# Expert outputs scattered into sums over tokens by an adding DMA, in place of 96 gathers behind the experts, with fewer table loads

## The chip, the core and the metric

The kernel runs on one core of a Trainium2 chip. The core has five engines with instruction queues of their own: TensorE (PE; weight loads are shown as PEld), VectorE (DVE), ScalarE (ACT), GpSimd (POOL) and SyncE (SP), which only issues DMAs here. 16 DMA engines serve all queues. The metric is the time of one execution on the device, in microseconds. The kernel before was timed at 1826.67 us (median of three runs, 1822.92 to 1840.09).

## The reference

The input is 2048 tokens of 512 numbers (4 sequences of 512). All weights are float32. In short:

```python
x = x + attn(layernorm(x))      # rmsnorm, W_in 512->2x1024, causal conv of 4 taps, silu gates, W_out; then rmsnorm and a ReLU MLP 512->2048->512
x = x + ffn(layernorm(x))
# ffn: 16 experts, top 6 of each token, and a shared expert for all tokens
probs = softmax(xf @ gate_w.T);  idx = top_k(probs + gate_b, 6);  c = probs at idx, 0 elsewhere
y = sum over e of c[:, e] * ((silu(xf @ w1[e].T + b1[e]) * (xf @ w3[e].T + b3[e])) @ w2[e].T + b2[e])     # hidden 352
z = (silu(xf @ ws1.T + bs1) * (xf @ ws3.T + bs3)) @ ws2.T + bs2                                         # hidden 704
```

Each token's result needs the outputs of its six experts, times their weights, in one sum. The output's biases b2 are added in another place (through a matmul with the weights), in both kernels.

## The kernel before

Every matmul is made of three float16 passes (high x high, high x low, low x high). The order of the work is laid down by `plan()`: a list of steps that every engine walks, each taking its part. `units` are the dense pieces of work: 16 + 16 units of the mixer, 32 of the MLP, 12 of the shared expert that run ahead of the experts and 12 behind them, each for one block of 512 tokens. In the MLP layer SP loads the experts' weights in pieces, ScalarE and VectorE split them into high and low halves, and SP stores them to `e_split`; `load_w` and `store_piece` issue these DMAs in the order of the steps.

**Routing.** When a block of the MLP is done, its rows go to `f_rows` in HBM, the gate picks six experts for each token, and `places` gives each pick its place among those of its expert. GpSimd writes the token's number to that place of `token_at` with 96 indirect DMAs (line 551). `slot_table` cuts each expert's tokens into slots of 128 rows: 111 slots, the most there can be. The table `slot_row` holds for each slot its column of tokens, the number of experts that must have been loaded, and the buffer of its weights (three buffers, EBUFS). With this case's inputs four experts have 16 slots, one 13, and eleven have 1 to 6; the last eight slots are empty. The experts with few tokens are numbers 2 to 10, in slots 32 to 53, and 12 and 13.

**A slot s** goes like this. GpSimd copies its column of token numbers and gathers the 128 rows (`gather`, lines 560 to 571), as soon as the rows of slot s-2 have been turned, since there are two row buffers. ScalarE issues the turn, a transposing DMA (`slot_rows`, line 843), in its own slot s-2, behind the silu of that slot. TensorE does the two up matmul groups (`slot_up`, line 691) and behind them the down group of slot s-2 (`slot_down`, line 705). VectorE first does the sums of slot s-3 (`slot_sums`, line 1271: from PSUM to `yout`, which has two halves), then the gate bias of slot s (line 1249), and the rest of its hidden rows; a second transposing DMA turns these (line 868). ScalarE stores the output of slot s-3 to `y_rows` (`store_slot`, line 860), and the half of `yout` is free for slot s-1 when this has landed (`y_stored`). Loops over four slots (`Fori`) run all this; the numbers of a slot come out of `slot_row` by table loads into registers: on TensorE four for each slot (`slot_buffer`, line 675, and `slot_loads`, line 679, in both `slot_up` and `slot_down`), on VectorE two, on GpSimd one.

**The tail.** `out_rows` has worked out, for each pick, in which row of `y_rows` its output lies. GpSimd gathers 128 such rows at a time, 96 times (line 591), into four buffers, and VectorE adds each, times its weight, to `acc` (`add_output`, line 1293). Beside that run the last 12 shared units. SP stores `acc`.

## Time and profile before

| | us |
|---|---|
| median of three runs | 1826.67 |
| profiled execution | 1827.34 |
| its span in the profile | 1825.6 |
| TensorE busy | 1494.8 (82%) |
| VectorE busy | 906.9 (50%) |
| ScalarE busy | 464.6 (25%) |
| GpSimd busy | 336.0 (18%) |
| mean granted TensorE clock, share of full | 0.944 |

Busy shares are means over stages that have different limits, so they say little here. The chain that ended last is 44% TensorE, 19% VectorE, 16% DMA and 9% "issue", time in which the engine waited for nothing that the profile shows. The DMA engines moved 293 MB. Group numbers of rows, below, are those that the prediction names. In a row of a group, "idle" is the time just before its instructions and the arrow tells what ended it; PEldq is TensorE's sequencer, ACTq ScalarE's.

### The profile page before, as it was taken

How to read it: one execution, taken by the hardware profiler on the slowest of the kernel's cores; microseconds unless marked ns; L12 is line 12 of the kernel's file. 1: busy time of each engine (PE TensorE's matmuls, PEld its weight loads, DVE VectorE, ACT ScalarE, POOL GpSimd, SP SyncE). 2: the span in 40 equal slices, each digit the busy share in tenths (PEclk: the TensorE clock that was granted, in tenths of full speed). 3: DMA queues.
4: the chain of work that ended last, by engine and by line, in shares of the span. 5: the costliest groups of instructions: out<-in, count | busy, mean ns of one | idle time of the engine just before them, and what ended most of it. 6: DMA issues, size and time to landing. Idle time of an engine off the chain costs nothing.

```text
span 1825.6 us, 27334 instructions
## 1 busy us (share of the span) xinstructions
PE 1494.8 (82%) x7579; PEld 735.1 (40%) x7580; DVE 906.9 (50%) x1691; ACT 464.6 (25%) x665; POOL 336.0 (18%) x430
## 2 busy tenths in 40 slices
PE   4789999989998759788788887886888888888873
PEld 2334444443343324333444443443444444444331
DVE  6766677555545546466343343432343344345565
ACT  4654455333324333321111111110111111111110
POOL 0000000000000051464111111110111211114665
PEclk9899999999999879898899999997999999999987
DMA  4211000578775864223867669999858756556557
GB/s 146 74 41 47 24 24 25 180 244 288 241 243 195 252 156 136 64 47 129 218 150 187 155 153 254 260 211 229 212 147 216 185 144 148 139 146 168 159 162 230
DMA packets 312422, 293.47 MB, mean 161 GB/s; under 512 B 236276, under 2 KB 237812, under 8 KB 311336
## 3 DMA queue, kind: packets, MB, share of 16 engines
q1 hardware_dynamic: 53736, 153.81, 25.6%
q10 hardware_dynamic: 238896, 84.25, 21.9%
q0 software_dynamic: 19728, 54.59, 11.2%
q8 instruction: 37, 0.61, 0.1%
q14 instruction: 25, 0.20, 0.0%
HBM read 161.79 MB, written 75.68 MB: 130 GB/s over the span
## 4 chain that ended last, share of the span: by engine, by line
PE 44%; DVE 19%; DMA 16%; issue 9%; ACT 7%; ACTq 2%; POOL 1%; SPq 1%; POOLq 0%; DVEq 0%
PE ring L691 20%; PE downs L705 11%; PE ring L604 8%; PE downs L615 5%; DMA staged<-w_moe 5%; DMA moe<-rows 3%; DMA rows<-y_rows,out_i 3%; DVE tmp L1055 3%; DVE moe L1010 2%; DVE acc L1349 2%; ACTq L909 2%; DMA rows<-f_rows,tokens_now 2%; DVE weights L1010 2%; POOL rows L591 1%; ACT moe L820 1%
## 5 line engine op out<-in xcount | busy, mean ns | idle before, releaser
L691 PE MATMUL ring<-weights,moe 128*128 x2664 | 425.5, 317 | 122.3 <-issue 108.5
L604 PE MATMUL ring<-xt,weights 128*128 128x512 f16 x2048 | 477.9, 386 | 15.6 <-DVE h L1062 9.2
L615 PE MATMUL downs<-weights,hidden 128*128 128x512 f16 x1408 | 351.8, 401 | 86.9 <-DVE acc L1349 54.8
L691 PEld LDWEIGHTS ring<-weights,moe 128*128 128x128 f16 x2664 | 257.9, 99 | 304.3 <-issue 173.9
L604 PEld LDWEIGHTS ring<-xt,weights 128*128 128x128 f16 x2048 | 202.4, 99 | 264.9 <-issue 18.2
L705 PE MATMUL downs<-weights,hidden 128*128 x999 | 239.4, 386 | 20.3 <-DMA weights<-e_split 8.7
L615 PEld LDWEIGHTS downs<-weights,hidden 128*128 128x128 f16 x1408 | 142.0, 102 | 277.0 <-issue 91.2
L551 POOL DMA_INDIRECT token_at<-token_no,table_i x96 | 101.4, 1057 | 739.4 <-DVE table_i L1163 711.4
L1249 DVE SCALAR_TENSOR_TENSOR sil<-ring,staged 128x352 f32<-128x352 f32 x111 | 58.2, 524 | 220.1 <-PE ring L691 210.6
L848 ACT ACTIVATE sil<-sil 128x352 f32<-128x352 f32 x111 | 55.1, 497 | 437.0 <-DVE sil L1249 404.6
L705 PEld LDWEIGHTS downs<-weights,hidden 128*128 128x128 f16 x999 | 98.0, 99 | 137.7 <-issue 53.5
L1010 DVE SCALAR_TENSOR_TENSOR moe<-staged,moe 128x1088 f16<-128x1088 f32 (+1 forms) x70 | 87.2, 1260 | 100.2 <-ACT moe L820 100.1
L568 POOL DMA_INDIRECT rows<-f_rows,tokens_now x111 | 110.0, 991 | 90.2 <-POOL tokens_now L565 87.1
L565 POOL COPY tokens_now<-tokens 128x1 int32 x111 | 20.2, 182 | 570.7 <-DMA moe<-rows 566.0
L1254 DVE SCALAR_TENSOR_TENSOR h<-ring,staged 128x352 f32<-128x352 f32 x111 | 58.1, 524 | 129.7 <-PE ring L691 129.7
L1263 DVE TENSOR_TENSOR xpad<-h,xpad 128x352 f16<-128x352 f32 x111 | 58.3, 525 | 122.6 <-ACT xpad L855 122.6
L855 ACT ACTIVATE xpad<-h 128x352 f16<-128x352 f32 x111 | 55.1, 497 | 251.1 <-DVE h L1258 184.0
L591 POOL DMA_INDIRECT rows<-y_rows,out_i x96 | 101.3, 1055 | 72.6 <-DVE acc L1293 38.4
L820 ACT ACTIVATE moe<-staged 128x1088 f16<-128x1088 f32 (+1 forms) x70 | 75.2, 1084 | 147.1 <-DMA staged<-w_moe 131.9
L1293 DVE SCALAR_TENSOR_TENSOR acc<-rows,weight_k,acc 128x512 f32<-128x512 f32 x96 | 69.3, 748 | 48.9 <-DMA rows<-y_rows,out_i 48.6
L1055 DVE SCALAR_TENSOR_TENSOR tmp<-xpad,convp,tmp 128x512 f32<-128x512 f32 x96 | 72.1, 751 | 28.7 <-ACT tmp L931 26.3
L1334 DVE SCALAR_TENSOR_TENSOR hidden<-ring,hidden 128x1024 f16<-128x1024 f32 x32 | 39.1, 1221 | 82.7 <-ACT hidden L946 82.6
(172 smaller groups left out, 897.2 us busy)
## 6 DMA issues: line engine op xcount, KB each, us to landing
staged<-w_moe SPq DMA_DIRECT2D x64, 544.0 KB, 5.1
e_split<-moe SPq DMA_DIRECT2D x64, 544.0 KB, 3.5
y_rows<-rows ACTq DMA_DIRECT2D x111, 256.0 KB, 2.3
weights<-e_split SPq DMA_DIRECT2D x16, 1408.0 KB, 8.7
weights<-e_split SPq DMA_DIRECT2D x16, 768.0 KB
rows<-x SPq DMA_DIRECT2D x8, 1024.0 KB, 5.3
staged<-w_mlp SPq DMA_DIRECT2D x8, 1024.0 KB, 5.4
staged<-w_mix SPq DMA_DIRECT2D x8, 768.0 KB, 4.3
```

What stands on the lines that cost most here:

```text
L551: pool.indirect_dma_start(token_at, bass.IndirectOffsetOnAxis(ap=table_i[:, b, t, k:k + 1].bitcast(U32), axis=0), token_no[:, b * NT + t:b ...
L568: pool.indirect_dma_start(xrow[:, par, :], None, f_rows, bass.IndirectOffsetOnAxis(ap=tokens_now[:, par:par + 1].bitcast(U32), axis=0)).th ...
L591: pool.indirect_dma_start(got(n), None, y_rows[0:FIRST_SLOTS[k] * SLOT, :], bass.IndirectOffsetOnAxis(ap=out_i[:, b, t, k:k + 1].bitcast(U ...
L604: mm = pe.matmul(ring[:, 2 * slot + m, :], w_of(pw, w0, P), rows_t(px, k), start=(k == 0 and n == 0), stop=(k == KD - 1 and n == 2))
L615: mm = pe.matmul(downs[:, t, :], hidden[:, hslot, ph, c, t * P:(t + 1) * P], w_of(pw, UP + c * D, D), start=(first and c == 0 and n == 0), ...
L691: mm = pe.matmul(ring[:, i % 2 * 2 + m, 0:HE], xs[:, i % RING, px * KD + k, :], expert(j, (2 * k + m) * HE, HE, pw), start=(k == 0 and n = ...
L705: mm = pe.matmul(downs[:, i % 2, :], hid[i % RING][:, ph * 3 + c, :], expert(j, EUP + c * D, D, pw), start=(c == 0 and n == 0), stop=(c == ...
L820: act.activation(dst, staged[:, i % 2, 0:cols], ACT.Copy, scale=WS).then_inc(w_high, 1)
L1010: dve.scalar_tensor_tensor(out=low, in0=staged[:, i % 2, 0:cols], scalar=WS, in1=high, op0=ALU.mult, op1=ALU.subtract).then_inc(w_ready, 1)
L1055: ins = dve.scalar_tensor_tensor(out=tmp[:, u % 2, :], in0=xpad[:, u % 2, tap:tap + TB], scalar=convp[:, cc, tap:tap + 1], in1=tmp[:, u % ...
L1263: dve.tensor_tensor(hrow[:, i % 2, HP:HP + HE], un, hrow[:, i % 2, 0:HE], ALU.subtract).then_inc(r_hid, 1)
L1293: dve.scalar_tensor_tensor(out=acc[:, b, t, :], in0=got(n), scalar=weight_k[:, b, t, k:k + 1], in1=acc[:, b, t, :], op0=ALU.mult, op1=ALU. ...
```

## The change

The output of a slot is no longer stored by ScalarE in rows of its own. VectorE multiplies it by the weight of each row's pick while it takes it out of PSUM, and GpSimd scatters it to the tokens' rows of one of two arrays in HBM, `sums_at0` and `sums_at1`, in turn, with a DMA that adds. To have weight and token together, GpSimd writes pairs (token, weight) to `place_at` in place of token numbers. Empty places point to 128 rows behind the tokens, one for each partition. The arrays are cleared by SP in the MLP layer (`clear_sums`, at the fifth unit of it). Behind the experts SP waits for all scatters and loads both sums, 1 MB at a time, and VectorE adds them (`add_sums`), four times two adds. `y_rows`, `out_rows` and the 96 gathers go.

Table loads: GpSimd now takes the waits for a slot's weights (`weights_here`) and counts them on for the others in `up_here` and `down_here`. TensorE loads one number for each slot, behind the up group, into one of four registers; VectorE loads one. GpSimd issues for slot i: gather(i), weights_here(i-1), scatter(i-7).

```diff
@@ -126,17 +124,14 @@
         steps += (down(n - 2) if n >= 2 else []) + before[n] + [("U", n)] + after[n]
     steps += down(ahead - 2) + down(ahead - 1)
 
-    tail = [("Y", N_SLOTS - 3), ("U", ahead), ("RD", N_SLOTS - 2), ("Y", N_SLOTS - 2), "adds", ("U", ahead + 1),
-            ("RD", N_SLOTS - 1), ("Y", N_SLOTS - 1), "adds"]
+    tail = [("Y", N_SLOTS - 3), ("U", ahead), ("RD", N_SLOTS - 2), ("Y", N_SLOTS - 2), ("U", ahead + 1),
+            ("RD", N_SLOTS - 1), ("Y", N_SLOTS - 1)]
     for n in range(ahead + 2, len(units)):
-        tail += down(n - 2) + [("U", n), "adds"]
-    tail += down(len(units) - 2) + ["adds"] + down(len(units) - 1)
-
-    places = [i for i, step in enumerate(tail) if step == "adds"]
...
 
-    f_rows = nc.dram_tensor("f_rows", [T, 2 * D], F16, kind="Internal").ap()
-    y_rows = nc.dram_tensor("y_rows", [N_SLOTS * SLOT, D], F32, kind="Internal").ap()
-
-    token_at = nc.dram_tensor("token_at", [E * T, 1], I32, kind="Internal").ap()
+    f_rows = nc.dram_tensor("f_rows", [T + P, 2 * D], F16, kind="Internal").ap()
+    sums_at = [nc.dram_tensor(f"sums_at{i}", [T + P, D], F32, kind="Internal").ap() for i in range(2)]
...
                 sp.dma_start(f_rows[b * TB:(b + 1) * TB, :].rearrange("(t p) d -> p t d", p=P),
                              frow.rearrange("p t h n -> p t (h n)")).then_inc(stored, 16)
+
+            def clear_sums():
+
+                sp.wait_ge(zeros_set, 1)
+                for dst in sums_at:
+                    sp.dma_start(dst[0:T, :].rearrange("(t p h) d -> t p (h d)", p=P, h=2).rearrange("t p n -> p t n"),
+                                 zeros.unsqueeze(1).to_broadcast([P, T // P // 2, 2 * D])).then_inc(zeroed, 16)
+                    sp.dma_start(dst[T:T + P, :], zeros[:, 0:D]).then_inc(zeroed, 16)
+                sp.dma_start(f_rows[T:T + P, :], zeros[:, 0:D].bitcast(F16)).then_inc(zeroed, 16)
 
             def load_table():
 
...
                 elif kind == "slots":
                     load_table()
+                elif kind == "U" and step[1] == N_MIX + 4:
+                    clear_sums()
...
                 load_expert(j)
+            for i in range(2):
+                sp.wait_ge(y_stored[i], 16 * ((N_SLOTS + 1 - i) // 2))
             for b in range(NB):
+                for i, dst in enumerate((nat, xin)):
+                    if b:
+                        sp.wait_ge(sums_used, 2 * b - 1 + i)
+                    sp.dma_start(dst, sums_at[i][b * TB:(b + 1) * TB, :].rearrange("(t p) d -> p t d", p=P)
+                                 ).then_inc(sums_loaded[i], 16)
+            for b in range(NB):
+                sp.wait_ge(sums_used, 2 * b + 2)
                 for t in range(NT):
                     sp.wait_ge(acc_added, sums(N_RUNS + b) + t + 1)
...
-            pool.dma_start(token_at.rearrange("(p q) a -> p (q a)", p=P), tokens[:]).then_inc(table_set, 16)
+            pool.iota(blank[:, :, 0], pattern=[[0, COLUMNS]], base=T, channel_multiplier=1).then_inc(pool_step, 1)
+            pool.memset(blank[:, :, 1], 0).then_inc(pool_step, 1)
...
+            pool.dma_start(place_at.rearrange("(p q) a -> p (q a)", p=P), blank.rearrange("p q a -> p (q a)")
+                           ).then_inc(table_set, 16)
+            pool.wait_ge(conv_ready, N_MIX)
+            pool.memset(zeros, 0.0).then_inc(zeros_set, 1)
...
-                            token_at, bass.IndirectOffsetOnAxis(ap=table_i[:, b, t, k:k + 1].bitcast(U32), axis=0),
-                            token_no[:, b * NT + t:b * NT + t + 1], None).then_inc(table_set, 16)
+                            place_at, bass.IndirectOffsetOnAxis(ap=table_i[:, b, t, k:k + 1].bitcast(U32), axis=0),
+                            pair_i[:, b, t, k, :], None).then_inc(table_set, 16)
...
-            def gather(s, par, free):
-
-                column = pool.value_load(slot_row[0:1, bass.ds(s * TABLE, 1)], min_val=0, max_val=E * T // P - 1)
+            def gather(s, i, free):
+
+                column = pool.value_load(slot_row[0:1, bass.ds(s * TABLE, 1)], min_val=0, max_val=COLUMNS - 1)
                 if free is not None:
-                    pool.wait_ge(x_turned[free[0]], free[1])
-                pool.tensor_copy(tokens_now[:, par:par + 1], tokens[:, bass.ds(column, 1)]).then_inc(now_ready, 1)
-                pool.wait_ge(now_ready, s + 1)
+                    pool.wait_ge(x_turned[(i - 2) % RING], free)
+                pool.tensor_copy(pair_now[:, i % PAIRS:i % PAIRS + 1, :], tokens[:, bass.ds(column, 1), :]
+                                 ).then_inc(pair_ready, 1)
+                pool.wait_ge(pair_ready, s + 1)
                 pool.sem_inc(gathering, 1)
                 pool.indirect_dma_start(
-                    xrow[:, par, :], None, f_rows,
-                    bass.IndirectOffsetOnAxis(ap=tokens_now[:, par:par + 1].bitcast(U32), axis=0)
-                    ).then_inc(rows_loaded[par], 16)
+                    xrow[:, i % 2, :], None, f_rows,
+                    bass.IndirectOffsetOnAxis(ap=pair_now[:, i % PAIRS, 0:1].bitcast(U32), axis=0)
+                    ).then_inc(rows_loaded[i % 2], 16)
+
+            def weights_here(s):
+
+                loads = pool.value_load(slot_row[0:1, bass.ds(s * TABLE + 1, 1)], min_val=1, max_val=E)
+                pool.wait_ge(e_loaded, loads * 16)
+                pool.wait_ge(b_loaded, loads * 16)
+                pool.sem_inc(up_here, 1)
+                pool.wait_ge(d_loaded, loads * 16)
+                pool.sem_inc(down_here, 1)
+
+            def scatter(s, i, free):
+
+                pool.wait_ge(r_y, s + 1)
+                if free is not None:
+                    pool.wait_ge(y_stored[i % 2], free)
+                pool.sem_inc(scattering, 1)
+                pool.indirect_dma_start(
+                    sums_at[i % 2], bass.IndirectOffsetOnAxis(ap=pair_now[:, i % PAIRS, 0:1].bitcast(U32), axis=0),
+                    yout[:, i % 2, :], None, compute_op=ALU.add).then_inc(y_stored[i % 2], 16)
+
+            def one_scatter(s):
+
+                scatter(s, s, 16 * (s // 2) if s >= 2 else None)
...
+            pool.wait_ge(zeroed, 16 * 5)
             for s in range(FIRST):
-                gather(s, s % 2, turned(s - 2) if s >= 2 else None)
-            with pool.Fori(0, LOOPED // RING) as t:
-                for i in range(FIRST, FIRST + RING):
-                    which, least = turned(i - 2)
-                    gather(t * RING + i, i % 2, (which, t * 16 + least))
-            for s in range(FIRST + LOOPED, N_SLOTS):
-                gather(s, s % 2, turned(s - 2))
...
-            for n in range(NB * NT * TOP):
-                k, b, t = got_tile(n)
-                if n % (NB * NT) == 0:
-
-                    for i in range(2):
-                        pool.wait_ge(y_stored[i], 16 * ((FIRST_SLOTS[k] + 1 - i) // 2))
-                if n >= ROWBUFS:
-                    pool.wait_ge(got_used, n - ROWBUFS + 1)
-                pool.indirect_dma_start(
-                    got(n), None, y_rows[0:FIRST_SLOTS[k] * SLOT, :],
-                    bass.IndirectOffsetOnAxis(ap=out_i[:, b, t, k:k + 1].bitcast(U32), axis=0)
-                    ).then_inc(got_loaded[n % ROWBUFS], 16)
+                gather(s, s, turned(s - 2)[1] if s >= 2 else None)
+                if s >= 1:
+                    weights_here(s - 1)
+            with pool.Fori(0, PAIRED // PAIRS) as t:
+                for i in range(FIRST, FIRST + PAIRS):
+                    gather(t * PAIRS + i, i, t * (PAIRS * 16 // RING) + turned(i - 2)[1])
+                    weights_here(t * PAIRS + (i - 1))
+                    scatter(t * PAIRS + (i - LAG), i - LAG, t * (PAIRS * 8) + 16 * ((i - LAG) // 2))
+            for s in range(FIRST + PAIRED, N_SLOTS + LAG):
+                if s < N_SLOTS:
+                    gather(s, s, turned(s - 2)[1])
+                if s - 1 < N_SLOTS:
+                    weights_here(s - 1)
+                one_scatter(s - LAG)
 
...
-
-                return pe.value_load(slot_row[0:1, bass.ds(s * TABLE + 2, 1)], min_val=0, max_val=EBUFS - 1)
-
-            def slot_loads(s):
-
-                return pe.value_load(slot_row[0:1, bass.ds(s * TABLE + 1, 1)], min_val=1, max_val=E)
+            slot_buffer = [pe.alloc_register(f"slot_buffer{i}") for i in range(RING)]
+
+            def load_buffer(s, i):
+
+                pe.load(slot_buffer[i % RING], slot_row[0:1, bass.ds(s * TABLE + 2, 1)])
+
+            def buffer_of(i):
+
+                return pe.snap(slot_buffer[i % RING], min_val=0, max_val=EBUFS - 1)
 
             def slot_up(s, i, x_landed, free):
 
-                j, loads = slot_buffer(s), slot_loads(s)
-                pe.wait_ge(e_loaded, loads * 16)
+                j = buffer_of(i)
+                pe.wait_ge(up_here, s + 1)
                 pe.wait_ge(x_turned[i % RING], x_landed)
                 if free is not None:
                     pe.wait_ge(r_un, free)
...
@@ -695,8 +736,8 @@
 
             def slot_down(s, i, h_landed, free):
 
-                j, loads = slot_buffer(s), slot_loads(s)
-                pe.wait_ge(d_loaded, loads * 16)
+                j = buffer_of(i)
+                pe.wait_ge(down_here, s + 1)
...
                 slot_up(s, s, turned(s)[1], s - 1 if s >= 2 else None)
+                if s + 1 < N_SLOTS:
+                    load_buffer(s + 1, s + 1)
                 if s >= 2:
                     one_down(s - 2)
...
-            def store_slot(s, i):
-
-                act.wait_ge(r_y, s + 1)
-                act.dma_start(y_rows[bass.ds(s * SLOT, SLOT), :], yout[:, i % 2, :]).then_inc(y_stored[i % 2], 16)
-
             def turn_hidden(s, i, free):
 
                 act.wait_ge(r_hid, s + 1)
...
                 if free is not None:
                     dve.wait_ge(y_stored[i % 2], free)
-                dve.tensor_scalar(yout[:, i % 2, :], downs[:, i % 2, :], 1 / WS, None, ALU.mult).then_inc(r_y, 1)
+                dve.wait_ge(pair_ready, s + 1)
+                dve.tensor_scalar(yout[:, i % 2, :], downs[:, i % 2, :], pair_now[:, i % PAIRS, 1:2].bitcast(F32), 1 / WS,
...
 
-            def add_output(n):
+            def add_sums(b):
 
                 nonlocal adds
-                k, b, t = got_tile(n)
-                dve.wait_ge(got_loaded[n % ROWBUFS], 16 * (n // ROWBUFS + 1))
-                if k:
-                    dve.wait_ge(got_used, n - NB * NT + 1)
-                dve.scalar_tensor_tensor(out=acc[:, b, t, :], in0=got(n), scalar=weight_k[:, b, t, k:k + 1],
-                                         in1=acc[:, b, t, :], op0=ALU.mult, op1=ALU.add).then_inc(got_used, 1)
-                adds = n + 1
+                for i, src in enumerate((nat, xin)):
+                    dve.wait_ge(sums_loaded[i], 16 * (b + 1))
+                    if i:
+                        dve.wait_ge(sums_used, adds)
+                    dve.tensor_tensor(acc[:, b], acc[:, b], src, ALU.add).then_inc(sums_used, 1)
+                    adds += 1
 
```

TensorE, in the loop over the slots. Before, ahead of the ups of a slot (behind the downs of another):

```order
L705 MATMUL downs<-weights,hidden 128x512 x2
L675 ISA
L675 TENSOR_LOAD slot_row
L675 ISA x2
L679 ISA
L679 TENSOR_LOAD slot_row
L679 ISA x2
L684 REGISTER_ALU
L685 REGISTER_ALU [waits e_loaded]
L691 ISA [waits r_un,x_turned0]
L691 MATMUL ring<-weights,moe 128x352
```

The same place now:

```order
L746 MATMUL downs<-weights,hidden 128x512 x2
L720 ISA
L726 REGISTER_ALU [waits up_here]
L728 REGISTER_ALU [waits x_turned0]
L732 ISA [waits r_un]
L732 MATMUL ring<-weights,moe 128x352
```

Both loads are gone from here; the one that is left stands between ups and downs. GpSimd, one slot of its loop before:

```order
L562 TENSOR_LOAD slot_row
L562 ISA x2
L565 ISA [waits x_turned2]
L565 COPY tokens_now<-tokens 128x1
L566 REGISTER_ALU
L568 DMA rows<-f_rows,tokens_now 128x1024 [waits now_ready]
```

and now:

```order
L581 TENSOR_LOAD slot_row
L581 ISA x2
L584 ISA [waits x_turned2]
L584 COPY pair_now<-rows 128x2
L586 REGISTER_ALU
L588 DMA rows<-f_rows,pair_now 128x1024 [waits pair_ready]
L595 ISA
L595 TENSOR_LOAD slot_row
L595 ISA x2
L596 REGISTER_ALU
L604 REGISTER_ALU [waits e_loaded,b_loaded,d_loaded]
L608 DMA sums_at1<-rows,pair_now 2176x512 [waits r_y,y_stored1]
```

The scatter of slot i-7 and the waits for the weights of slot i-1 stand between two gathers. VectorE's sums of a slot wait for `y_stored` as they did, but this now counts scatters:

```order
L1292 TENSOR_SCALAR rows<-downs,pair_now 128x512 [waits pair_ready,y_stored1,r_dn]
L1264 ISA
L1264 TENSOR_LOAD slot_row
L1264 ISA x2
L1267 REGISTER_ALU
L1269 ISA [waits r_gate,up_here]
L1269 SCALAR_TENSOR_TENSOR sil<-ring,staged 128x352
```

Before, this piece had a second table load (line 1243 and line 1244) ahead of the gate bias of the slot.

## Rows read from the trace of the kernel before

**Rows 1.** Busy time by stretch: span, each engine busy (instructions), TensorE clock, DMA share, GB/s.

```profile
871.44:1094.29 222.85, 182.91 (x1040) 100.52 (x1038) 86.82 (x160) 31.78 (x64) 38.04 (x66) 0.98 0.69 173
1094.29:1300.27 205.98, 155.31 (x825) 82.23 (x826) 66.93 (x123) 24.33 (x49) 28.61 (x48) 0.93 1.01 240
1663.86:1825.60 161.74, 108.05 (x460) 46.30 (x458) 96.78 (x140) 16.07 (x25) 94.82 (x90) 0.84 0.62 183
```

**Rows 2.** Chain of waits, one quiet slot: start, length (us), what.

```profile
1606.81 3.75 PE ring L691 x24
1610.56 1.94 PE downs L705 x9
1612.50 1.17 issue
```

**Rows 3.** Two source lines in TensorE's sequencer (min/median/max ns), and a wait.

```profile
L675 PEldq TENSOR_LOAD <-slot_row x222: 297/314/892, 868.2 to 1674.1; - x111
...
L679 PEldq TENSOR_LOAD <-slot_row x222: 294/309/967, 869.5 to 1674.7; - x111
...
PE ring L691 <- issue: 108.5, 99, 10.5
```

**Rows 4.** DMA issues in the crowded slots, 1094 to 1300 us: count, us to landing (median).

```profile
rows<-f_rows,tokens_now POOLq DMA_INDIRECT x24, 7.2
```

**Rows 5.** Lines from 1664 us on, and the last row of the timeline.

```profile
L591 POOL DMA_INDIRECT rows<-y_rows,out_i x90 | 94.8, 1054 | 57.3 <-DVE acc L1293 38.4 <-issue 18.9
L1293 DVE SCALAR_TENSOR_TENSOR acc<-rows,weight_k,acc 128x512 f32<-128x512 f32 x94 | 67.9, 748 | 48.9 <-DMA rows<-y_rows,out_i 48.6
...
1820.44 2.48 DVE L1349 SCALAR_TENSOR_TENSOR acc<-downs,acc 128x512 f32<-128x512 f32 x4
```

**Rows 6.** Chain in the dense layers; the add of x; the load of x.

```profile
161.63 5.18 PE ring L604 x24
169.41 5.18 PE ring L604 x24
...
L1317 DVE TENSOR_TENSOR acc<-acc,rows 128x2048 f32<-128x2048 f32 x4 | 9.1, 2280 | 0.0
...
rows<-x SPq DMA_DIRECT2D x8, 1024.0 KB, 5.3
```

**Rows 7.** Timeline of one quiet slot: start, length, engine, line, out<-in [idle before].

```profile
1602.30 0.53 DVE L1249 SCALAR_TENSOR_TENSOR sil<-ring,staged 128x352 f32<-128x352 f32 x1 [2.21 <-PE ring L691]
...
1602.96 1.25 ACTq L843 DMA_TRANSPOSE moe<-rows  x1
...
1606.16 0.18 POOL L565 COPY tokens_now<-tokens 128x1 int32 x1 [4.66 <-DMA moe<-rows]
...
1607.14 0.98 POOL L568 DMA_INDIRECT rows<-f_rows,tokens_now  x1 [0.80 <-POOL tokens_now L565]
```

**Rows 8.** Timeline after a disturbed slot, where VectorE's sums came late.

```profile
1431.86 0.68 DVE L1271 TENSOR_SCALAR rows<-downs 128x512 f32<-128x512 f32 x1
...
1433.42 0.52 DVE L1249 SCALAR_TENSOR_TENSOR sil<-ring,staged 128x352 f32<-128x352 f32 x1 [0.88 <-issue]
```

**Rows 9.** DMA view of the quiet stretch (queue's share; issues: KB, us to landing), and its window.

```profile
q0 software_dynamic: 1920, 6.29, 13.9%
...
y_rows<-rows ACTq DMA_DIRECT2D x24, 256.0 KB, 2.2
...
rows<-f_rows,tokens_now POOLq DMA_INDIRECT x24, 3.3
...
1443.37:1606.80 163.43, 138.70 (x792) 75.82 (x793) 65.56 (x120) 23.84 (x48) 27.98 (x49) 1.00 0.59 145
```

**Rows 10.** SP's queue from 360 to 440 us, and timeline: the first gather and the first turn.

```profile
q1 hardware_dynamic: 7459, 21.45, 79.2%
...
856.54 1.02 POOL L568 DMA_INDIRECT rows<-f_rows,tokens_now  x1 [0.84 <-POOL tokens_now L565]
...
866.81 1.26 ACTq L843 DMA_TRANSPOSE moe<-rows  x1
```

More of the change, by code:

```diff
@@ L41 @@
 BIAS_ROWS = 96
-ROWBUFS = 4
-FIRST_SLOTS = [min(N_SLOTS, (TOP * T + (E - TOP + k + 1) * (SLOT - 1)) // SLOT) for k in range(TOP)]
+LAG = 7
+PAIRS = 12
+COLUMNS = E * T // P + 1
 HP = 3 * P
@@ L110, in plan @@
         after[last + 6].append(("places", b))
-        after[at[MLP, 1, NB - 1, 3] + 8 + b].append(("rows", b))
     after[at[MLP, 1, NB - 1, 3] + 7].append(("slots",))
@@ L127, in plan @@
     steps += down(ahead - 2) + down(ahead - 1)
[L129 to L130 removed]
+    tail = [("Y", N_SLOTS - 3), ("U", ahead), ("RD", N_SLOTS - 2), ("Y", N_SLOTS - 2), ("U", ahead + 1),
+            ("RD", N_SLOTS - 1), ("Y", N_SLOTS - 1)]
     for n in range(ahead + 2, len(units)):
[L132 to L139 removed]
+        tail += down(n - 2) + [("U", n)]
+        if n >= ahead + 4 and n % 2 == 0:
+            tail.append(("S", (n - ahead - 4) // 2))
+    tail += down(len(units) - 2) + down(len(units) - 1)
+    assert [s[1] for s in tail if s[0] == "S"] == list(range(NB))
     return units, ahead, steps, tail
@@ L1345, in walk @@
                         if adds:
[L1346 removed]
+                            dve.wait_ge(sums_used, adds)
                         for t in range(NT):
@@ L1362, in walk @@
                         slot_table()
-                    elif kind == "rows":
-                        out_rows(step[1])
                     elif kind == "low":
```

105 lines of the change are left out of this document (43 added, 62 removed).

## The prediction

> **What bounds the kernel now.** I read four views: the busy time by stretch for the stages, the chain of waits for what sets the end in each, the timeline for one slot, and the DMA view for the queues. The dense layers and the first shared units run to 871 us, the 111 slots from there to 1663.9 us, and the tail to 1825.6 us [rows 1]. The reader should see three different limits.
>
> In the quiet stretches of the slot stage TensorE sets the pace. 24 slots take 163.4 us [rows 9], 6.81 us a slot, and the chain runs through matmuls and "issue" alone: 3.75 us of up, 1.94 us of down, 1.17 us of issue in the slot shown [rows 2]. That issue time has a visible cause. Four table loads and their register work stand in TensorE's sequencer for each slot (222 of L675 and 222 of L679 over 111 slots, medians 314 and 309 ns), two ahead of down and two ahead of up [rows 3]. Over all slots the ups waited 108.5 us in 99 places for nothing but issue [rows 3].
>
> Slots 32 to 56, from 1094.3 to 1300.3 us, are crowded. 25 slots take 206 us, 8.24 us each, at a DMA share of 1.01 [rows 1], because experts with few tokens follow one another and nine are loaded there; a gather then takes 7.2 us to land in place of 3.3 [rows 4, 9].
>
> In the tail 96 gathers go out one by one from GpSimd, two thirds of whose idle time ahead of a gather ends with VectorE's add, which waits for a gather in turn [rows 5]. TensorE is busy 108.1 of 161.7 us at a granted clock of 0.84. So the gather loop bounds the tail.
>
> **The tail.** The 96 gathers and 96 adds (748 ns each) go. Twelve shared units stay. A unit whose ups and downs follow closely takes 7.78 us (161.63 to 169.41) [rows 6]. The last up of the slots ends at 1663.86, where the tail's window begins [rows 1]; three slot downs of 1.94 are then left, 5.8 us, and 12 x 7.78 = 93.4: TensorE would be done at 1763.1. From the start of the last evacuation to the end it was 1825.6 - 1820.4 = 5.2 us [rows 5], stores included. That gives 1768.3, a **gain of 57 us**; I take 56. What is new here must hide under it: two loads of 1 MB for each block (5.3 us each by the page of the profile for rows<-x [rows 6]) and two adds of 2.28 us (the add of x, L1317, has the same shape [rows 6]). Eight of each are 42 and 18 us against 93; they may start about 20 us into the tail, when the last scatter has landed, and are asked for at units 4, 6, 8 and 10, 31 to 78 us into it. If the loads came at twice their price, the last block would be late by about 20 us, and that would show.
>
> **The slots, quiet part.** TensorE now loads one number for a slot, behind up, where the array still has work queued. With the issue gone, a slot is 3.75 + 1.94 = 5.69 us [rows 2]. That is a floor, and it would be reached only if nothing else closes a longer loop. I find one that does. The output buffer has two halves. The half that VectorE fills for slot s-3 is free for slot s-1 once its scatter has landed, and the scatter is now on GpSimd, behind gather(s+4), which waits for the turn of slot s+2, which ScalarE issues after its silu of slot s, which waits for VectorE, which does the sums first. Around once, which is two slots:
> - turn issued to landed and seen by GpSimd: 1602.96 to 1606.16, 3.2 us [rows 7]
> - copy to gather issue: 1606.16 to 1607.14, 0.98; the gather itself 0.98 [rows 7]
> - gap to the next indirect DMA, with a table load and three satisfied waits in it: 0.3 is the gap that the tail shows between gathers [rows 5], and a table load is 0.31 [rows 3]; together 0.6
> - the scatter from issue to landing: L, not in this trace
> - late sums to the next L1249: 1431.86 to 1433.42, 1.56 us, with two table loads between; with one, 1.56 - 0.31 and some register work, 1.1 us [rows 8]
> - L1249 to the turn's issue: 1602.30 to 1602.96, 0.66 [rows 7]
>
> The sum is 7.5 + L us for two slots. For **L**, the nearest rows are the gather of 256 KB at 3.3 us on the same queue and the plain store of 256 KB at 2.2 us [rows 9]. Below these nothing is likely, since the scatter must read what it adds to. Above, I have no row of this kind; the gather in the crowded stretch, at 7.2 us, is the slowest one shown of its size [rows 4]. The gather's transfer keeps the 16 engines busy for 13.9% of 163.4 us over 24, 0.95 us each; a second read of the same size adds about that, and a queue shared with the gathers some more. I take L = 5.0, which makes 12.5 us for two slots, **6.3 a slot** (ends 3.3 and 7.2: 5.69, where TensorE takes over, and 7.35). Over the 85 slots outside the crowded part, (6.81 - 6.30) x 85 = **43 us gained**.
>
> A rule bears on L. The Trainium skill (DMA: Bandwidth & Descriptors, Anatomy of one DMA) fits a GpSimd-issued DMA as 2.0 us plus bytes over 436 GB/s; as an estimate from that page 256 KB would take 2.6 us the loop would lie under TensorE's floor and the kernel would take rival A's 1701 us. The gather's row (3.3 us) speaks against it here. The same skill (Collectives: The Full Stack, The bandwidth ceiling) says that an add in a DMA needs two source reads for each write and so runs at half the rate; no run here shows it yet.
>
> **The slots, crowded part.** DMA engines are full there, so TensorE's saving is worth nothing. The store of 0.95 us at most becomes a scatter of 1.9 us, engines' time: 25 x 0.95 = 24 us more at a share of 1.0, if all of it is exposed, 0 if the wait for one expert's weights covers it. GpSimd also takes over the waits for weights and stands in them before it gathers and scatters on. I take **12 us lost**.
>
> **Ahead of the slots.** SP puts 9.2 MB of zeros (two sums of 2176 x 512 floats, and 128 rows) into its queue in the MLP layer, between piece loads. That queue moved 21.45 MB in 80 us at 79% [rows 10], so the zeros hold it for 9.2 / 21.45 x 80 x 0.79 = 27 us. Two staged pieces (each some 5 us) and about a unit of TensorE's work lie ready, so I expose **10 us**, with ends 0 and 27. Fetching the weight of each pick moves ahead of the table writes and costs VectorE no more in all; the first gather was issued at 856.5 and ScalarE turned its rows at 866.8 [rows 10]; with 3.3 us to land that leaves 7 us, in which a table write that is 3 us late hides. GpSimd's gather(2) now stands behind the first expert's down weights: **3 us**. The four out_rows steps go, beside TensorE's work: nothing.
>
> **Sum**, on the profiled execution (span 1825.6, 1827.3 with what lies around it, 0.7 above the median of 1826.7): 1827.3 + 10 + 3 - 43 + 12 - 56 = **1753 us**.
>
> **Rivals.**
> - A, TensorE takes the whole gain: L is under 3.9, the loop under 5.69. Then 1.12 x 85 = 95 in place of 43: 1701. For it speaks that a slot's DMA work is only 0.59 of its time now [rows 9]; against it that the scatter must at least be a gather, and that DMA work per time rises.
> - B, the slower one: the adding scatter is the bound. Break-even is where the slots lose what the tail brings: 56 - 13 - 12 = 31 us over 85 slots, 7.2 us a slot, L = 6.9. At L = 8 a slot is 7.8 us everywhere quiet (+85 us) and the crowded part loses 25: 1827.3 + 13 + 85 + 25 - 56 = 1894. For it: 7.2 us for a plain gather where the engines are full, and my ignorance of what an add costs; against it: in the quiet part they would be full at 0.8 at most ((0.59 x 6.81 + 0.95) / 6.3).
> - C, contention eats it: zeros 27, start 8, quiet slots 6.6 (18 gained), crowded 24 lost, tail 56: 1827.3 + 27 + 8 - 18 + 24 - 56 = 1812.
> - D, the table loads only move. GpSimd has two per slot now, VectorE one. Its own time for a slot, 0.18 + 0.79 + 0.98 + 0.3 + 1.05 and 2 x 0.45 for loads, is 4.2 us, under 5.69, so I give this no case of its own.
>
> Chances: the forecast 0.48, A 0.19, C 0.18, B 0.13, others 0.02. The **range** is 1685 (A with the zeros hidden) to 1835 (C with L near 7). Within 1% of 1826.7, which is about what can be told from no change, lies half of C and a little of the forecast's edge: 0.12. Faster 0.77, slower 0.11.
>
> **What would show it.** In the changed trace: the issue time before up near zero; DMA from issue to landing of the scatter (5.0), and VectorE's sums waiting for y's landing in most quiet slots; quiet slots of 6.3 us; TensorE without gaps from the last slot on, and the end within 105 us of it; a gap of about 10 us some units into the MLP layer. It would be wrong if the sums wait for nothing (A), if the loop is longer than 13.6 us (B), or if the crowded slots take over 230 us (C).

## The result, and the profile after

The changed kernel takes **1910.23 us** (median of four runs, 1901.96 to 1919.39). The kernel before took 1830.01 us beside it (1822.92 to 1840.09): ratio 1.0435, 95% interval 1.0353 to 1.0518, so **4.4% slower**. Forecast were 1753 us in a range of 1685 to 1835. The profiled execution took 1902.65 us with a span of 1901.0, 75.4 more than before. Runs of one kernel differ by up to 3% here, so ratios, in this section and below, use the runs within 1.5% of a kernel's fastest, while the times given are medians of all its runs.

The stages in us, by the start of TensorE's work on slots 0, 3, 32, 57 and 107, and the end of the last up of the slots:

| stretch | before | after | difference | forecast |
|---|---|---|---|---|
| ahead of the slots | 871.4 | 893.8 | +22.4 | +10 |
| slots 0 to 2 | 25.8 | 25.6 | -0.2 | +3 |
| slots 3 to 31 (29) | 197.1 | 204.1 | +7.0 | -15 |
| slots 32 to 56 (25, crowded) | 206.0 | 281.3 | +75.3 | +12 |
| slots 57 to 106 (50) | 340.4 | 367.5 | +27.1 | -26 |
| the last slots | 23.2 | 25.0 | +1.8 | -2 |
| tail | 161.7 | 103.7 | -58.0 | -56 |

The busy time by stretch of the changed kernel, to be read against [rows 1]: slots 0 to 31, the crowded ones, the rest, the tail.

```profile
893.80:1123.50 229.70, 184.98 (x1039) 104.34 (x1038) 84.28 (x154) 30.81 (x62) 84.11 (x92) 0.94 0.81 162
1123.50:1404.80 281.30, 163.91 (x827) 87.81 (x826) 68.64 (x125) 24.84 (x50) 70.35 (x76) 0.81 0.94 180
1404.80:1797.30 392.50, 318.74 (x1776) 177.66 (x1775) 149.44 (x272) 53.66 (x108) 152.04 (x157) 0.96 0.80 146
1797.30:1901.00 103.70, 99.32 (x460) 44.55 (x457) 48.89 (x55) 16.80 (x26) 6.20 (x4) 1.00 0.47 138
```

The tail is what the forecast said: TensorE is busy for 99.3 of 103.7 us. (The DMA share is the time of all packets, added up, over the time of 16 engines, so it can pass 1.) In the slots TensorE is busy 81% and the DMA share is 0.80 in the quiet part from slot 57 on, 58% and 0.94 in the crowded one. Where nothing is full, as in the quiet part, a loop of waits is to be looked for. The chain of waits from 1630 to 1648 us shows the loop (start, length, what):

```profile
1626.27 5.35 DMA sums_at<-rows,pair_now
...
1632.74 0.54 DVE sil L1269
1633.42 0.05 issue
1633.47 4.22 DMA moe<-rows
...
1637.88 0.17 POOL pair_now L584
...
1638.98 0.18 POOL rows L588
...
1640.39 5.56 DMA sums_at<-rows,pair_now
...
1647.05 0.54 DVE sil L1269
1647.78 0.05 issue
1647.83 3.68 DMA moe<-rows
```

TensorE is not in it. The adding scatter lands and lets VectorE write the output half; the gate bias of the next slot follows, and behind it the turn, the gather and the next scatter. From 1633.47 to 1647.83, 14.36 us, two slots pass. The waits of the whole run (us in total, times, longest) say the same. TensorE's waits for issue are 30 in place of 99 [rows 3], but longer, and what ended them is not shown:

```profile
ACT sil L895 <- DVE sil L1269: 606.0, 105, 23.0
DVE rows L1292 <- DMA sums_at<-rows,pair_now: 372.6, 77, 20.9
PE ring L732 <- issue: 117.0, 30, 15.4
PE ring L732 <- DMA moe<-rows: 98.1, 28, 18.1
```

### The profile page after: what moved, and what is told of

Read it like the earlier page. It is cut to its first block, busy times and chain, and to the rows that moved or that the text cites. A ratio compares the mean times of both kernels' runs of the same rounds, so it can differ in the third digit from the quotient of the medians.

```text
span 1901.0 us, 25869 instructions
## 1 busy us (share of the span) xinstructions
PE 1507.4 (79%) x7579; PEld 750.3 (39%) x7580; DVE 851.2 (45%) x1573; ACT 465.3 (24%) x665; POOL 423.5 (22%) x447
## 4 chain that ended last, share of the span: by engine, by line
DMA 37%; PE 23%; DVE 18%; issue 8%; ACT 6%; ACTq 2%; POOLq 2%; DVEq 2%; SPq 1%; POOL 1%
DMA moe<-rows 14%; DMA sums_at<-rows,pair_now 14%; PE ring L643 10%; PE downs L654 6%; DMA staged<-w_moe 5%; PE ring L732 4%; DVE tmp L1093 3%; DVE moe L1048 2%; PE downs L746 2%; ACTq L949 2%; DVE weights L1048 2%; DVE acc L1370 1%; DVE sil L1269 1%; DVEq L1264 1%; DMA staged<-w_mlp 1%
## 5 line engine op out<-in xcount | busy, mean ns | idle before, releaser
L732 PE MATMUL ring<-weights,moe 128*128 x2664 | 459.8, 334 | 217.1 <-issue 117.0
L732 PEld LDWEIGHTS ring<-weights,moe 128*128 128x128 f16 x2664 | 273.9, 104 | 410.1 <-issue 246.9
L654 PE MATMUL downs<-weights,hidden 128*128 128x512 f16 x1408 | 344.5, 395 | 70.5 <-DVE acc L1370 37.4
L1292 DVE TENSOR_SCALAR rows<-downs,pair_now 128x512 f32<-128x512 f32 x111 | 83.2, 750 | 384.0 <-DMA sums_at<-rows,pair_now 372.6
L608 POOL DMA_INDIRECT sums_at<-rows,pair_now x111 | 180.5, 1626 | 115.5 <-issue 81.5
L568 POOL DMA_INDIRECT place_at<-pair_i,table_i x96 | 103.1, 1074 | 446.3 <-DVE table_i L1202 418.2
L588 POOL DMA_INDIRECT rows<-f_rows,pair_now x111 | 114.1, 1028 | 91.1 <-POOL pair_now L584 85.1
L584 POOL COPY pair_now<-rows 128x2 int32 x111 | 34.7, 312 | 417.9 <-DMA moe<-rows 414.0
L867 ACT ACTIVATE moe<-staged 128x1088 f16<-128x1088 f32 (+1 forms) x70 | 75.3, 1085 | 176.9 <-DMA staged<-w_moe 161.5
L1278 DVE TENSOR_TENSOR h<-h,sil 128x352 f32<-128x352 f32 x111 | 58.6, 528 | 40.9 <-ACT sil L895 40.7
```

What stands on the lines that cost most here:

```text
L568: pool.indirect_dma_start(place_at, bass.IndirectOffsetOnAxis(ap=table_i[:, b, t, k:k + 1].bitcast(U32), axis=0), pair_i[:, b, t, k, :], N ...
L588: pool.indirect_dma_start(xrow[:, i % 2, :], None, f_rows, bass.IndirectOffsetOnAxis(ap=pair_now[:, i % PAIRS, 0:1].bitcast(U32), axis=0)) ...
L608: pool.indirect_dma_start(sums_at[i % 2], bass.IndirectOffsetOnAxis(ap=pair_now[:, i % PAIRS, 0:1].bitcast(U32), axis=0), yout[:, i % 2, : ...
L654: mm = pe.matmul(downs[:, t, :], hidden[:, hslot, ph, c, t * P:(t + 1) * P], w_of(pw, UP + c * D, D), start=(first and c == 0 and n == 0), ...
L732: mm = pe.matmul(ring[:, i % 2 * 2 + m, 0:HE], xs[:, i % RING, px * KD + k, :], expert(j, (2 * k + m) * HE, HE, pw), start=(k == 0 and n = ...
L867: act.activation(dst, staged[:, i % 2, 0:cols], ACT.Copy, scale=WS).then_inc(w_high, 1)
```

## Experiments

Eleven kernels ran. Theory 1: the loop through the two halves of `yout` sets the slots' pace. Theory 2: the add makes the scatter long and loads the DMA engines. Theory 3: GpSimd's new waits for the weights hold gathers and scatters back. Ratios are to the kernel before, timed beside each; experiments 6 and 7 have none. Slot times are from one profiled execution of each kernel. The quiet slots are given as two numbers, for slots 3 to 31 and 57 to 106, and the crowded ones, 32 to 56, as one sum; in the change they are 7.04, 7.35 and 281 us.

**1. The scatter ahead of the gather on GpSimd.** The loop is closed because scatter(i-7) stands behind gather(i).

```diff
                 for i in range(FIRST, FIRST + PAIRS):
+                    scatter(t * PAIRS + (i - LAG), ...)
                     gather(t * PAIRS + i, i, ...)
                     weights_here(t * PAIRS + (i - 1))
-                    scatter(t * PAIRS + (i - LAG), ...)
```

> The changed kernel with one edit: on GpSimd the scatter of slot i-7 stands ahead of the gather of slot i, not behind it and behind the waits for the weights. The same DMAs, the same table loads. Theory 1 (the loop through the half of the output buffer holds the slots): the scatter goes as soon as VectorE has its rows, some 9 us earlier, the sums stop waiting (372.6 us in the changed kernel, to under 50), ScalarE turns the rows of slot s+2 again 2.9 us behind the start of up(s) (9 to 11 now), quiet slots fall from 7.0-7.35 to 5.5-6.0 us and the crowded part from 281 to about 215 us: 1910 - 85 x 1.5 - 65 = about 1720 us. Theory 2 (what the adding DMA puts on the 16 DMA engines makes turns and gathers slow, whoever waits): the turns still take their 4.1 us and the slots stay within 0.3 us of now: 1880 or more. Theory 3 (the waits for weights on GpSimd make the crowded part long): quiet slots gain, the crowded part stays above 260 us: about 1785.

Measured: 1766.25 us, ratio 0.9691 (0.954 to 0.9841), 144 us less than the change. Quiet slots take 6.32 and 6.23 us, the crowded ones 221 us together. VectorE's wait for the scatter fell from 372.6 us to this:

```profile
DVE rows L1292 <- DMA sums_at<-rows,pair_now: 81.1, 59, 10.4
```

Same instructions, same bytes, another order in one queue. Theory 3 asked for over 260 us in the crowded slots and falls here. Theory 1 has the direction, but its numbers were too good: about 1720 us, quiet slots of 5.5 to 6.0 and under 50 us of this wait were expected.

**2. Four output buffers.** The half for slot s waits for the scatter of slot s-4, no longer s-2.

```diff
-        yout = rows[:, 0, 2:4]
+        def yout(i):
+            return rows[:, i // 2 % 2, 2 + i % 2, :]
...
-    slot_sums(t * PAIRS + (i - 3), i - 3, t * (PAIRS * 8) + 16 * ((i - 3) // 2))
+    slot_sums(t * PAIRS + (i - 3), i - 3, t * (PAIRS * 8) + 16 * ((i - 3) // 2 - 1))
```

> The changed kernel with four buffers for a slot's output rows in place of two (two of them in the half of rows that the tail's sums use later). The order on GpSimd stays. Theory 1: the sums of slot s-1 wait for the scatter of slot s-5, which went two slots earlier, so the loop is cut as well as by scatter_first: about 1720 us, within 15 of that run. Theory 2: 1880 or more. If GpSimd's own queue is what is late (gather behind scatter), this run stays slower than scatter_first by some tens of us.

Measured: 1740.09 us (1714.90 to 1766.06), ratio 0.9547 (0.9382 to 0.9713). The profiled execution was the fastest, 1714.90 us; in it quiet slots take 5.93 and 5.97 us, the crowded ones 201. No wait of VectorE for the scatter is listed any more. Expected were about 1720 us, within 15 of experiment 1; measured are 26 less than experiment 1. The windows of the three stretches show what is full now:

```profile
892.00:1089.70 197.70, 178.26 (x1040) 102.98 (x1039) 86.90 (x158) 31.52 (x64) 82.93 (x92) 0.96 0.99 189
1089.70:1290.70 201.00, 152.90 (x827) 84.90 (x825) 68.60 (x126) 25.06 (x51) 71.53 (x75) 0.90 1.08 251
1290.70:1609.40 318.70, 302.48 (x1773) 174.62 (x1774) 147.60 (x268) 53.12 (x107) 154.98 (x160) 0.98 1.06 181
```

In the last one TensorE is busy for 302.5 of 318.7 us, and the DMA share is 1.06. Theory 1 stands: opening the loop is worth 170 us by the medians.

**3. The scatter without its add** (left out is the sum over picks: a row keeps one pick's value).

```diff
-                    yout[:, i % 2, :], None, compute_op=ALU.add).then_inc(y_stored[i % 2], 16)
+                    yout[:, i % 2, :], None).then_inc(y_stored[i % 2], 16)
```

> The changed kernel with a plain scatter: the rows overwrite what is there, nothing is added, so the sums over experts are left out of the computation. Same rows, same order, same waits. It prices the add alone. Theory 1 with a cheap add: issue to landing falls from 5.1 by about 1 us, which is 0.5 us a slot: 1860 us. Theory 2 (the second read is what loads the engines): turns and gathers fall back to 3.2 and 3.5 us too, about 2.5 us in the loop, 1.2 a slot, and the crowded part gives back 50 us: about 1760. If the add costs nothing here: 1905 to 1915.

Measured: 1808.76 us (ten runs), ratio 0.9879 (0.9827 to 0.9931), 101 us less than the change. The landing fell to 3.9 us, quiet slots to 6.29 and 6.84, the crowded ones to 242 us together. VectorE still waits 320.7 us for the scatter: the loop stays closed, only shorter. The result lies between what theory 1 (1860) and theory 2 (1760) expected; the turns did not fall back to 3.2 us, as theory 2 asked (median 4.1 in this stretch). GpSimd's queue and the scatter's row, from slot 57 to the last up, the change first (packets, MB, share; issues, landing), then this kernel:

```profile
q0 software_dynamic: 11985, 27.89, 40.9%
...
sums_at<-rows,pair_now POOLq DMA_INDIRECT x55, 5.2
```

```profile
q0 software_dynamic: 8560, 28.06, 26.6%
...
sums_at<-rows,pair_now POOLq DMA_INDIRECT x56, 3.9
```

Nearly the same bytes take 0.409 x 392.5 = 160.5 us of 16 engines with the add and 0.266 x 364.9 = 97.1 without. Less 0.95 us for each gather [rows 9], an estimate for one scatter is (160.5 - 51 x 0.95) / 55 = 2.0 us with the add and (97.1 - 52 x 0.95) / 56 = 0.85 without; the DMA view counts 51 and 52 gathers there.

**4. The sums cleared at the program's fifth unit**, where no piece of an expert is loaded.

```diff
-        zeros = xpad[:].rearrange("p a n -> p (a n)")[:, 0:2 * D]
+        zeros = moe[:, 0:4 * D].bitcast(F32)
...
-                elif kind == "U" and step[1] == N_MIX + 4:
+                elif kind == "U" and step[1] == 4:
```

> The changed kernel, but the two sums are cleared from the fifth unit of the mixer on, from another tile of zeros, while the DMA engines are all but idle; not in the MLP layer. All else as in the changed kernel. If the 24.5 us that the first shared unit starts later (767.2 for 742.7) are the zeros between the piece loads, this run is 22 to 25 us faster than the changed kernel: about 1887. If they come from something else in that stretch (pairs, the weights' picks), it stays at 1905 or more.

Measured: 1887.55 us (1871.70 to 1904.80), ratio 1.0291 (1.0151 to 1.043), 23 us less than the change; the slots begin at 871.8 us (893.8 in the change, 871.4 before). All of the loss ahead of the slots was the zeros. Not all of it reaches the end in the profiled execution, which is only 7 us shorter than that of the change: slots 3 to 31 take 7.41 us each and the crowded ones 291 together. In the changed kernel SP's queue reads so in the timeline (start, length, line, what):

```profile
382.91 0.82 SPq L440 DMA_DIRECT2D sums_at<-xpad  x1
383.77 0.98 SPq L442 DMA_DIRECT2D sums_at<-xpad  x1
384.79 1.76 SPq L440 DMA_DIRECT2D sums_at<-xpad  x1
386.59 8.63 SPq L442 DMA_DIRECT2D sums_at<-xpad  x1
395.27 2.66 SPq L443 DMA_DIRECT2D f_rows<-xpad  x1
```

ScalarE waits for pieces from 320 to 450 us (us, times, longest):

```profile
ACT moe L867 <- DMA staged<-w_moe: 66.4, 16, 23.6
```

The longest is 23.6 us. In the kernel with the clearing moved it is 6.8:

```profile
ACT moe L868 <- DMA staged<-w_moe: 51.5, 18, 6.8
```

**5. The table loads alone**, on the kernel before: the change's edits to `slot_up` (TensorE's and VectorE's), `slot_down`, `load_buffer` and `weights_here`, while store, gathers and adds stay.

```diff
+            def weights_here(s):
+                loads = pool.value_load(slot_row[0:1, bass.ds(s * TABLE + 1, 1)], min_val=1, max_val=E)
+                pool.wait_ge(e_loaded, loads * 16)
...
-                j, loads = slot_buffer(s), slot_loads(s)
-                pe.wait_ge(e_loaded, loads * 16)
+                j = buffer_of(i)
+                pe.wait_ge(up_here, s + 1)
```

> The kernel before with the table loads of the change alone: TensorE loads one number behind its up group, GpSimd takes the waits for weights, VectorE loads one number; store, 96 gathers and 96 adds stay as before. Theory (the issue time ahead of up was the quiet slots' limit): up issue wait near zero, quiet slots from 6.81 to about 5.6 us (up to down to up is 5.52 in the trace of the change), 85 x 1.2 = 100 us, crowded slots as before (206 us), tail as before (162): about 1730 us. Rival (the crowded stretch and the weights' loads take back what comes sooner, since the same bytes must come in less time): quiet slots 5.6 but crowded 240 us or more, about 1765. Rival that the table loads were never worth their issue time: over 1800.

Measured: **1725.54 us**, ratio 0.9453 (0.9424 to 0.9482). Quiet slots take 5.62 and 5.69 us, crowded ones 191 us. The window of slots 57 to the end, against [rows 9]:

```profile
1256.40:1561.50 305.10, 300.53 (x1773) 174.65 (x1774) 145.59 (x269) 53.12 (x107) 65.21 (x109) 0.99 0.80 191
```

TensorE is busy 98.5% of the stretch. The waits for issue ahead of up fell from 108.5 us [rows 3] to this:

```profile
PE ring L709 <- issue: 22.9, 6, 10.7
```

It was the two loads ahead of the ups that cost. The two ahead of the downs stood in the sequencer while the ups still ran: in the kernel before the downs waited for issue only this much.

```profile
PE downs L705 <- issue: 4.3, 9, 2.2
```

**6. The scatter alone**: the change without its table loads.

```diff
-                j = buffer_of(i)
-                pe.wait_ge(up_here, s + 1)
+                j, loads = slot_buffer(s), slot_loads(s)
+                pe.wait_ge(e_loaded, loads * 16)
...
             def weights_here(s):
+                return
```

> The change without its table loads: TensorE loads four numbers for a slot and VectorE two, GpSimd takes no waits for weights; scatter, sums and tail as in the change. Theory (the two-half output loop of 14.4 us for two slots hides TensorE's issue time, and has one table load less on GpSimd but one more on VectorE): quiet slots 7.2 to 7.5, 1895 to 1925, no difference to the change. Rival (the waits for weights and the table load on GpSimd are what made the loop long): quiet slots 6.8, under 1870.

Measured: 1919.41 us (four runs, 1884.68 to 1938.34), with quiet slots of 7.5 us. The runs spread over 54 us, around the change's 1910.23: with the loop closed, the table loads bring nothing that can be told. Theory 3 falls here too: GpSimd takes no wait for weights, and VectorE still waits 301.5 us for the scatter and the crowded slots take 284 us (in the change GpSimd's scatters waited 14.2 us, 5 times, for weights).

**7. Four output buffers, TensorE's four table loads put back.**

```diff
-                j = buffer_of(i)
+                j, loads = slot_buffer(s), slot_loads(s)
+                pe.wait_ge(e_loaded, loads * 16)
                 pe.wait_ge(up_here, s + 1)
```

> Four output buffers, and TensorE's four table loads for a slot put back as in the kernel before (GpSimd still waits for the weights). Theory (with the output loop gone, TensorE's issue time is exposed again): quiet slots 6.7 to 6.8 in place of 5.95, 85 x 0.85 = 70 us, 1785 to 1810 in all. Rival (the DMA engines, at 1.0 of their share in the quiet slots, are the limit with four buffers, and the table loads hide under that): quiet slots 6.1 or less, at most 15 us over the version with four buffers (1740 median, 1713 profiled).

Measured: 1859.93 us (1831.88 to 1863.85) against 1740.09 with four buffers alone. Quiet slots take 7.29 and 7.40 us, where 6.7 to 6.8 were expected. Here the loads cost 120 us, more than expected. The chain of waits shows 1.27 and 1.89 us of issue ahead of the ups of two quiet slots, for the 1.17 of [rows 2]. One more wait stands there, and the mean load of the buffer's number took 0.51 us for 0.43 before; whether these make up the difference was not tried.

```profile
1603.16 1.27 issue
1604.43 3.75 PE ring L734 x24
1608.18 2.05 PE downs L749 x9
1610.23 1.89 issue
```

**8. Four output buffers and early clearing.** Both edits shown above.

> Four output buffers and the clearing of the sums moved to the fifth unit of the program, where no piece of an expert is loaded. Theory (the two losses are of their own and add): 22 us under four buffers, first shared unit at 745 in place of 765, profile 1691, median about 1700 to 1718. Rival (slots started earlier meet the experts' loads and give it back in slots 3 to 32, which took 7.41 a slot in place of 7.04 when the clearing alone was moved): 1710 profiled, no difference.

Measured: 1740.62 us (six runs), ratio 0.9511 (0.9474 to 0.9549): nothing beside the median of four buffers alone. The slots start 17 us earlier (874.8), but slots 32 to 56 take 243 us in this profile, 201 in that of experiment 2. That the gain is given back agrees with the rival, but not in the place that it named: slots 3 to 31 took 5.79 us each. Where it goes is not shown by these two profiles, since that of experiment 2 is 25 us below its kernel's median.

**9. The same with the scatter ahead of the gather.**

> Four output buffers, early clearing, and the scatter issued ahead of gather on GpSimd. Theory (with four buffers the loop is open, so the order on GpSimd no longer matters): the same as four buffers with early clearing within 8 us. Rival (the scatter still comes late behind the gather at times): a gain of 10 us or more over it. A scatter first can also hold the gather back: 5 to 10 us slower.

Measured: 1736.86 us, ratio 0.9496 (0.9449 to 0.9543). As the theory said, the order on GpSimd is worth nothing once the buffers are four. The crowded slots take 223 us in this profile.

**10. Four buffers, early clearing, no add** (the sums over picks are left out).

> Four output buffers and early clearing, the scatter without its add (the sums over picks are left out: each row keeps one pick's value). Theory (with the loop gone, what is left of the scatter's price is the engine time of the add, 2.0 against 0.95 us per slot over 16 engines): quiet slots 5.55 to 5.65, crowded 192 to 200 us in place of 243, profile 1660 to 1675. Rival (the scatter's place on GpSimd's queue, not its bytes, crowds slots 32 to 56): crowded 225 or more, profile 1700 or more.

Measured: 1686.2 us, ratio 0.9232 (0.9173 to 0.9292), 54 us below experiment 8. Quiet slots take 5.62 and 5.82 us, the crowded ones 211: over the expected 200. With the loop open the add itself costs 54 us. Theory 2 is thus right in part: the add is dear, 101 us with the loop closed and 54 with it open, but the loop is worth more.

**11. The table loads alone, with eight buffers in the tail.** The slots' row and output buffers serve the 96 gathers too.

```diff
+        def got_buffer(n):
+            return n % ROWBUFS if n < NB * NT else n % DEEP
...
-                if n >= ROWBUFS:
-                    pool.wait_ge(got_used, n - ROWBUFS + 1)
+                if got_free(n):
+                    pool.wait_ge(got_used, got_free(n))
```

> The table loads alone, plus eight buffers in place of four for the 96 gathers of the tail (the other four are the slots' row and output buffers, which are free once the last output is stored). Theory (GpSimd's waits for VectorE's adds, 35.4 us in the tail, come from the four buffers; with eight it issues one gather every 1.07 + 0.30 us, 96 x 1.37 = 131 us from 1554): the tail 142 in place of 161 us, 1704 to 1710 against 1725. Rival (VectorE, with 96 adds of 0.75 us and the units' work, or the transfers are the limit there): within 6 us of the table loads alone.

Measured: **1711.13 us**, ratio 0.937 (0.9332 to 0.9409), the fastest complete kernel of the study. The tail fell from 161.0 us in experiment 5 to 144.8, close to the 142 expected. GpSimd's waits in the tail, this kernel's window from 1563 us on:

```profile
POOL rows L622 <- issue: 26.2, 86, 0.3
POOL rows L622 <- DVE acc L1329: 11.1, 7, 3.9
```

Against 35.1 us, 29 times, with four buffers. What is left is GpSimd's own 1.07 + 0.30 us a gather.

## Why the prediction was wrong

The forecast span was 1751.3 (1753 less the 1.7 us around the span), the measured one 1901.0: 149.7 us off. That is 9 ahead of the slots and in the first three, 79 in the quiet slots, 63 in the crowded ones and -2 in the tail.

- **What bounds the kernel before**: right. Without the issue time quiet slots take 5.62 to 5.69 us in place of 6.81 (experiment 5), where the forecast's floor was 5.69. Of the four loads that it blamed only the two ahead of the ups were in the way (experiment 5).
- **Tail**, -56: right, -58.
- **The loop** was found and closed where the forecast put it, but its sum was mis-sized: 14.4 us for two slots, not 12.5. Means over slots 8 to 28 and 78 to 105, forecast in brackets: turn to copy 4.26 (3.2), copy to gather 1.10 (0.98), gather to scatter 1.78 (1.58), scatter to sums 5.43 (L = 5.0), sums to gate bias 1.01 (1.1), gate bias to turn 0.79 (0.66). The unknown L was nearly right. The step that failed is that the known pieces were taken from one quiet slot of the kernel before, as if the change left them alone: the turn was 1.06 us longer in the changed one. Over the same slots the kernel before has 3.5 us on average, so 0.3 of this is the choice of the slot and the rest came with the change. A slot is 7.2 us, near the upper end of the range given for it (7.35), and the break-even that rival B named. The range of the whole kernel was added up wrongly: C's terms with L near 7 give 1827.3 + 27 + 8 + 85 x (7.25 - 6.81) + 24 - 56 = about 1867, not 1835.
- **Crowded slots**, +12 with ends 0 and 24: the step that failed worst. They were priced by engine time, as if the loop ended where the DMA engines are full. The loop runs there too, and each DMA in it is longer: turn to copy 9.8 us on average, scatter to sums 6.6, 11.25 us a slot. The turn's 6.9 us (mean) in the crowded slots of the kernel before, with 6.6 for the scatter, would have made (6.9 + 0.98 + 1.58 + 6.6 + 1.1 + 0.66) / 2 = 8.9 us a slot, an estimate of 223 us in place of 206. That half or more of the loss of 75 us is the loop is shown, its exact share is not: with four buffers and the same bytes the 281 us are 201, 243 and 223 in three profiles (experiments 2, 8 and 9). The saving in table loads, taken as nothing there, may be some us: 191 and 201 in experiments 5 and 11, for 206.
- **Zeros**, +10 with ends 0 and 27: +22. The queue was held for as long as worked out: the first zeros were issued at 382.9 and the last landed at 410.9, 28 us for the forecast's 27. "Two pieces and a unit lie ready" was the wrong step: ScalarE waited up to 23.6 us for a piece. With the clearing moved the slots start where they did before. **GpSimd's gather(2)**, +3: nothing.
- **Rivals**: A's price was right for another kernel. Its 5.69 us a slot comes with the store of before (5.62 to 5.69); with four buffers it is 5.95. B named the place and the side but not the way, since it needed L = 8; at L = 5.4 its outcome came about. Its argument against itself, a DMA share of 0.8 at most, did not hold once the slots were short: 1.06 in experiment 2. C had the zeros about right (27 for 22) and the crowded part far too cheap (24 for 75). D was rightly given no case.
- **The pages.** By the estimate from the Trainium skill (DMA: Bandwidth & Descriptors, Anatomy of one DMA), 2.6 us for 256 KB, the kernel would have been rival A; the trace differs: 3.9 us for the plain scatter, 5.2 with the add. The Trainium skill says of the adding step of a ReduceScatter that it needs two source reads and so reaches half the rate of a copy (Collectives: The Full Stack, The bandwidth ceiling). For this local scatter experiment 3 has an estimated 2.0 us of the engines for 0.85, a little worse than half.

What the change is made of: its table loads alone bring 100 us; its scatter takes 58 us from the tail and, even with the loop open, gives about all of that back in the slots. The best repaired version of it took 1736.86 us and the table loads alone 1725.54, each beside the same runs of the kernel before; the intervals of their ratios overlap (0.9449 to 0.9543 and 0.9424 to 0.9482), so which of the two is faster is not settled. Two things stay open. Slots 32 to 56 took 201 us in one profile and 243 in another of nearly the same slots, and 191 and 201 in two kernels whose slots are identical (experiments 5 and 11); I did not find what decides it. And why the turn takes 4.3 us in the changed kernel's quiet slots for 3.5 before (means) was not isolated: without the add, at a lower DMA share, it was 4.5.

## What to carry to other kernels

When a DMA is moved to another queue, follow its completion around: who waits for it, what that one lets go, and whether this comes back to an instruction ahead of the DMA in its new queue. If it does, add buffers or put the DMA ahead before anything else is tuned, and size the loop for each stretch with that stretch's own durations, expecting them to grow. Run the parts of a combined change alone: here one part was worth 5% and the other hid it. And hold the time of a profiled execution against the median of its kernel's runs before a stage is read from it: the crowded slots differed by 42 us between the profiles of experiments 2 and 8.

## What the runs showed of the hardware

- An indirect DMA that adds, 128 rows of 2048 bytes on GpSimd's queue, landed after 5.2 us (median, at a DMA share of 0.80) where the plain one took 3.9 (at 0.70), and cost the 16 engines an estimated 2.0 us for 0.85. The profile counts 11985 packets where the plain one has 8560, for nearly the same megabytes (experiment 3). By the traces' packet records the adding scatter moves 2048 bytes a packet, in 0.25 us on average, and the plain one 4096, in 0.23 us (gathers among them): half the bytes in no less time. GpSimd itself was busy 1.63 us with each adding scatter, for 1.02 with each gather (means, experiment 8).
- A table load on TensorE took 0.31 us (median). Two of them with their register work stood in 1.17 us of issue time between downs and ups [rows 2], while the two between ups and downs cost next to nothing, since the ups were still running (4.3 us of issue in the whole kernel). Leaving TensorE one load, behind the ups, and VectorE one, with the waits for weights on GpSimd, was worth 100 us of 1826 (experiment 5).
